# Graph attention with residual LayerNorm: nodes finished in 32 pieces inside the group loop, and a conditional extra pass

**Trace summary.** One profiled execution on the slowest core, in us unless ns is written; L12 is line 12 of the kernel. 1 busy time (PEld: TensorE's weight loads), 2 busy tenths in 40 slices (PEclk: granted clock), 3 DMA queues, 4 the chain that ended last, 5 costly groups with the idle time before them and its releaser, 6 DMA issues.

```text
span 2100.1 us, 40575 instructions
## 1 busy us (share of the span) xinstructions
PE 1807.6 (86%) x8306; PEld 1596.1 (76%) x8306; DVE 1242.1 (59%) x3444; ACT 292.0 (14%) x1331; POOL 1552.9 (74%) x1632
## 2 busy tenths in 40 slices
PE   6899988888888888888888888888888888888883
PEld 5799977777777777777777777777777777777772
DVE  6566655555555555555555555555555555555556
ACT  4211111111111111111111111111111111111104
POOL 6677777777777777777777777777777777777772
PEclk8555555555555555555555555555555555555555
DMA  6555544444544444444444444444444444444542
GB/s 226 172 144 139 142 134 132 132 134 131 134 130 134 131 134 131 135 131 134 132 134 132 133 132 133 132 133 132 131 134 131 134 131 135 131 134 130 135 130 86
DMA packets 207175, 284.26 MB, mean 135 GB/s; under 512 B 59301, under 2 KB 138890, under 8 KB 207146
## 3 DMA queue, kind: packets, MB, share of 16 engines
q0 software_dynamic: 76864, 157.00, 28.7%
q1 hardware_dynamic: 130282, 126.94, 20.7%
HBM read 272.70 MB, written 11.00 MB: 135 GB/s over the span
## 4 chain that ended last, share of the span: by engine, by line
POOL 59%; issue 21%; DMA 6%; DVE 6%; PE 5%; POOLq 1%; DVEq 1%; ACT 1%; SPq 0%; ACTq 0%
POOL kv L395 59%; DMA kv<-kv_table,idx 5%; PE banks L790 2%; PE banks L818 1%; DVE prod L541 1%; DVE msg L528 1%; PE banks L808 1%; DVE score L562 1%; DVEq L553 1%; DMA q_table<-q_parts 1%; PE banks L740 1%; DVE hot_bf L512 1%; POOLq L393 0%; POOLq L404 0%; ACT y L721 0%
## 5 line engine op out<-in xcount | busy, mean ns | idle before, releaser
L395 POOL DMA_INDIRECT kv<-kv_table,idx x1580 | 1504.3, 952 | 490.8 <-issue 404.6
L790 PE MATMUL banks<-w_all,edge 97*128 97x96 f32 x3224 | 804.4, 431 | 233.8 <-DVE prod L547 230.3
L790 PEld LDWEIGHTS banks<-w_all,edge 97*128 97x128 f32 x3224 | 719.7, 328 | 273.4 <-issue 247.3
L818 PEld LDWEIGHTS banks<-hot,msg 128*104 128x104 f32 x3224 | 657.8, 294 | 84.1 <-issue 74.8
L818 PE MATMUL banks<-hot,msg 128*104 128x32 f32 x3224 | 594.5, 349 | 6.8 <-DVE msg L528 6.8
L541 DVE TENSOR_TENSOR prod<-kv,banks 128x384 f32<-128x384 f32 x395 | 218.7, 554 | 573.4 <-DMA kv<-kv_table,idx 573.4
L808 PE MATMUL banks<-q_diag,hot_t 128*128 128x384 bf16 x1209 | 469.0, 526 | 0.9
L698 ACT ACTIVATE msg<-clipped 128x32 f32<-128x32 f32 x403 | 92.4, 229 | 1371.4 <-DVE clipped L569 1369.4
L547 DVE TENSOR_TENSOR prod<-prod,banks 128x384 f32<-128x384 f32 x403 | 223.1, 554 | 13.9
L562 DVE TENSOR_REDUCE score<-prod 128x32 f32<-128x384 f32 x403 | 219.9, 546 | 0.1
L808 PEld LDWEIGHTS banks<-q_diag,hot_t 128*128 128x128 bf16 x1209 | 161.2, 149 | 77.0 <-issue 73.5
(11 more groups left out here) (61 smaller groups left out, 237.6 us busy)
## 6 DMA issues: line engine op xcount, KB each, us to landing
edge<-in_edge_tiles SPq DMA_DIRECT2D x403, 192.0 KB, 2.6
q_diag<-q_table SPq DMA_DIRECT2D x1612, 18.0 KB
kv<-kv_table,idx POOLq DMA_INDIRECT x1580
kv_table<-kv_stage SPq DMA_DIRECT2D x10, 480.0 KB, 3.0
q_table<-q_parts SPq DMA_DIRECT2D x10, 360.0 KB, 3.6
x_buf<-in_x_tiles SPq DMA_DIRECT2D x10, 240.0 KB, 3.4
x_res<-in_x_rows SPq DMA_DIRECT2D x10, 210.0 KB
out_nodes<-y SPq DMA_DIRECT2D x10, 210.0 KB
```

The source lines that it names most:

```text
L395: nc.gpsimd.indirect_dma_start(out=kv[s][:, j, :], out_offset=None, in_=kv_table, in_offset=bass.IndirectOffsetOnAxis(ap=idx[s][:, j:j + 1 ...
L790: last = nc.tensor.matmul(e_ps[b1][:, j * DIM:(j + 1) * DIM], edge[s1][:, j * TILE:(j + 1) * TILE], w_edge, start=True, stop=True)
L818: last = nc.tensor.matmul(sum_ps[b1], msg[b1][:, j, :], hot[slot(u, -1)][:, j, :], start=(j == 0), stop=(j == GROUP_TILES - 1))
```

**Old kernel.**

- time, median of 3: 2105.34 us (2103.51 to 2106.97)
- the profiled execution: time: 2102.13 us
- the profiled execution: span: 2100.1 us
- TensorE busy: 1807.6 us, 86%
- VectorE busy: 1242.1 us, 59%
- GpSimd busy: 1552.9 us, 74%
- ScalarE busy: 292.0 us, 14%
- mean granted TensorE clock: 0.512 of full speed
- chain that ended last: POOL 59%, issue 21%, DMA 6%, DVE 6%, PE 5%

**Reference program.**

```python
# 6250 nodes, 206250 edges (100000 random ones, both ways, and one self-loop a node), sorted by dst
Q_h = (x @ Wq + bq).reshape(N, 8, 12)        # K_h, V_h alike
E = (edge_attr @ We + be).reshape(-1, 8, 12)
score = K_h[src_idx] * Q_h[dst_idx] / sqrt(12) * E
score = exp(clip(score.sum(-1, keepdims=True), -5.0, 5.0))
msg = V_h[src_idx] * score
wV = segment_sum(msg, dst_idx, num_segments=N)
Z = segment_sum(score, dst_idx, num_segments=N)
h_out = wV / (Z + 1e-06)
x = _layernorm(x + h_out.reshape(N, 96), axis=-1)
```

**Change tried.**

- Nodes are finished in 32 pieces of 190 (95 partitions x 2), one in each turn of twelve groups from the third turn on, with its steps spread over the groups 3 to 7 of the turn: VectorE copies the piece's columns of `acc`, TensorE transposes them, VectorE divides, adds x, takes the statistics and normalises, ScalarE takes the square root. SyncE loads x at group 0 of the turn and stores the piece at group 9.
- The 170 nodes left are finished after the loop, in the same manner; their x is loaded ahead of the loop.
- All of the pieces' buffers are single.
- Ahead of the loop VectorE compares the end of each piece with the first destination of the group (turn's third) that must be beyond it; if one fails, the number of passes grows by one. In each pass all pieces are computed and stored.
- The first two turns are unrolled outside the loop instead of one. Addition of x moves from GpSimd to VectorE, and normalisation from ScalarE to VectorE.

```diff
+LOOP_START = 2
...
+PIECE_PARTITIONS = 95
+PIECE_TILES = 2
+PIECE = PIECE_PARTITIONS * PIECE_TILES
+PIECES = NODES // PIECE
+REST_PARTITIONS = (NODES - PIECES * PIECE) // PIECE_TILES
+REST_HEAD = 80
+PIECE_U = 3
...
+        piece_acc = sb("piece_acc", [MSG, PIECE_TILES, PIECE_PARTITIONS])
+        piece_ends = sb("piece_ends", [P, PIECES])
+        late = sb("late", [P, PIECES])
+        late_any = sb("late_any", [P, 1])
+        high_own = sb("high_own", [P, 1])
...
-        node_ps = [banks[0:NODE_PARTITIONS, 4 * h:4 * h + 4, :].rearrange("p a b -> p (a b)")[:, 0:CHUNK * P]
-                   .rearrange("p (t d) -> p t d", d=P) for h in range(2)]
+        node_ps = banks[0:PIECE_PARTITIONS, 7, 0:PIECE_TILES * MSG].rearrange("p (t m) -> p t m", m=MSG)
...
-            for g in range(first, KV_SLOTS):
+            for g in range(first, KV_SLOTS * LOOP_START):
                 step(g // KV_SLOTS, g % KV_SLOTS)
-            with eng.Fori(1, LOOP_END) as i:
+            with eng.Fori(LOOP_START, LOOP_END) as i:
                 for u in range(KV_SLOTS):
                     step(i, u)
             for g in range(KV_SLOTS * LOOP_END, last + 1):
...
+        def piece_done(p, i, k=0):
+            return p * PIECES + i + (k - 1)
+        def has_piece(i):
+            return not isinstance(i, int) or i >= LOOP_START
...
+                def store_piece(i):
+                    first = sp.snap(PIECE * (i - LOOP_START))
+                    sp.wait_ge(normed_ready, piece_done(p, i))
+                    sp.dma_start(out[bass.ds(first, PIECE), :]
+                                 .rearrange("(p t) d -> p (t d)", t=PIECE_TILES), piece_buffers["normed"][:, :]
+                                 ).then_inc(out_written, 16)
                 def step(i, u):
+                    if has_piece(i) and u == 0:
+                        first = sp.snap(PIECE * (i - LOOP_START))
+                        count = sp.snap(piece_done(p, i))
+                        sp.wait_ge(out_written, 16 * count)
+                        sp.wait_ge(residual_read, count)
+                        sp.dma_start(piece_buffers["x_res"][:, :],
+                                     x_nodes[bass.ds(first, PIECE), :]
+                                     .rearrange("(p t) d -> p (t d)", t=PIECE_TILES)).then_inc(residual_ready, 16)
+                    if has_piece(i) and u == PIECE_U + 6:
+                        store_piece(i)
...
-            def load_residual(c):
-                h = c % NODE_BUFS
-                if c >= NODE_BUFS:
-                    sp.wait_ge(y_ready, c - NODE_BUFS + 1)
-                t = slice(CHUNK * c, CHUNK * (c + 1))
...
+                store_piece(GROUPS // KV_SLOTS)
+            rest = out[PIECES * PIECE:NODES, :].rearrange("(p t) d -> p (t d)", t=PIECE_TILES)
+            sp.wait_ge(out_written, (passes * PIECES + 1) * 16)
+            sp.wait_ge(rest_normed_ready, 1)
+            sp.dma_start(rest[0:REST_HEAD, :], rest_buffers["normed"][0:REST_HEAD, :]).then_inc(rest_written, 16)
+            sp.dma_start(rest[REST_HEAD:REST_PARTITIONS, :], rest_buffers["normed"][REST_HEAD:REST_PARTITIONS, :]
+                         ).then_inc(rest_written, 16)
+            sp.wait_ge(rest_written, 32)
...
+            link(nc.gpsimd.iota(piece_ends[:, :], [[PIECE, PIECES]], base=PIECE, channel_multiplier=0,
+                                allow_small_or_imprecise_dtypes=True))
...
-            for c in range(CHUNKS):
-                h = c % NODE_BUFS
-                pool.wait_ge(attn_ready, c + 1)
-                pool.wait_ge(residual_ready[h], 32 * (c // NODE_BUFS + 1))
...
-                nc.gpsimd.tensor_tensor(y[h][:, :, :], attn[c % 2][:, :, :], x_res[h][:, :, :],
-                                        ALU.add).then_inc(y_ready, 1)
...
-                    nc.vector.tensor_reduce(high[:, 0:1], rel[:, :], AX.X, ALU.max).then_inc(high_ready, 1)
+                    nc.vector.tensor_reduce(high_own[:, :], rel[:, :], AX.X, ALU.max)
+                    dve.wait_ge(ids_made, 5)
+                    link(nc.vector.tensor_tensor(
+                        late[:, :], piece_ends[:, :],
+                        base_f[:, KV_SLOTS * LOOP_START + PIECE_U - 1:GROUPS:KV_SLOTS], ALU.is_gt))
+                    link(nc.vector.tensor_reduce(late_any[:, :], late[:, :], AX.X, ALU.max))
+                    link(nc.vector.scalar_tensor_tensor(out=high[:, 0:1], in0=late_any[:, :], scalar=float(WINDOW),
+                                                        in1=high_own[:, :], op0=ALU.mult, op1=ALU.add))
+                    dve.sem_inc(high_ready, 1)
...
+            def add_z(buf, n):
+                return nc.vector.tensor_scalar(buf["z"][:, :, :], node_ps[0:n, :, DIM:MSG], 1e-6, None, ALU.add)
+            def invert_z(buf):
+                return nc.vector.reciprocal(buf["rz"][:, :, :], buf["z"][:, :, :])
+            def scale_sums(buf, n):
+                return nc.vector.tensor_tensor(
+                    buf["attn"][:, :].rearrange("p (t h d) -> p t h d", h=HEADS, d=HEAD_DIM),
+                    node_ps[0:n, :, 0:DIM].rearrange("p t (h d) -> p t h d", d=HEAD_DIM),
+                    buf["rz"][:, :, :].unsqueeze(3).to_broadcast([n, PIECE_TILES, HEADS, HEAD_DIM]), ALU.mult)
+            def add_residual(buf):
+                return nc.vector.tensor_tensor(buf["y"][:, :], buf["attn"][:, :], buf["x_res"][:, :], ALU.add)
+            def row_stats(buf):
+                for t in range(PIECE_TILES):
+                    last = nc.vector.bn_stats(buf["stats"][:, t, :], buf["y"][:, DIM * t:DIM * (t + 1)])
+                return last
...
+            def row_moments(buf):
+                for t in range(PIECE_TILES):
+                    last = nc.vector.bn_aggr(buf["mean_var"][:, t, :], buf["stats"][:, t, :])
+                return last
+            def normalise(buf):
+                for t in range(PIECE_TILES):
+                    last = nc.vector.tensor_scalar(buf["normed"][:, DIM * t:DIM * (t + 1)],
+                                                   buf["y"][:, DIM * t:DIM * (t + 1)],
+                                                   buf["mean_var"][:, t, 0:1], buf["rstd"][:, t:t + 1],
+                                                   ALU.subtract, ALU.mult)
+                return last
+            dve.sem_inc(node_ps_read, 1)
+            dve.sem_inc(residual_read, 1)
...
+                    if piece and u == PIECE_U + 1:
+                        dve.wait_ge(node_ps_ready, piece_done(p, i))
+                        add_z(piece_buffers, PIECE_PARTITIONS).then_inc(z_ready, 1)
+                    if piece and u == PIECE_U + 2:
+                        dve.wait_ge(residual_ready, 16 * piece_done(p, i))
+                        dve.wait_ge(node_ps_read, piece_done(p, i, 1))
+                        add_residual(piece_buffers).then_inc(residual_read, 1)
+                    if piece and u == PIECE_U + 4:
+                        dve.wait_ge(std_ready, piece_done(p, i))
+                        nc.vector.reciprocal(piece_buffers["rstd"][:, :], piece_buffers["std"][:, :]
+                                             ).then_inc(rstd_ready, 1)
...
+                        if piece and u == PIECE_U + 3:
+                            dve.wait_ge(stats_ready, piece_done(p, i))
...
+                    if piece and u == PIECE_U + 3:
+                        row_moments(piece_buffers).then_inc(mean_var_ready, 1)
+                    if piece and u == PIECE_U + 1:
+                        dve.wait_ge(z_ready, piece_done(p, i))
+                        invert_z(piece_buffers).then_inc(rz_ready, 1)
...
+                    if piece and u == PIECE_U + 1:
+                        dve.wait_ge(rz_ready, piece_done(p, i))
+                        scale_sums(piece_buffers, PIECE_PARTITIONS).then_inc(node_ps_read, 1)
+                    if piece and u == PIECE_U + 2:
+                        dve.wait_ge(residual_read, piece_done(p, i, 1))
+                        row_stats(piece_buffers).then_inc(stats_ready, 1)
+                    if piece and u == PIECE_U + 4:
+                        dve.wait_ge(rstd_ready, piece_done(p, i))
+                        normalise(piece_buffers).then_inc(normed_ready, 1)
...
+                    if piece and u == PIECE_U:
+                        dve.wait_ge(acc_done, done(p, i, u, -2))
+                        nc.vector.tensor_copy(piece_acc[:, :, :],
+                                              acc[:, bass.ds(PIECE * (i - LOOP_START), PIECE)
+                                                  ].rearrange("m (p t) -> m t p", t=PIECE_TILES)
+                                              ).then_inc(piece_ready, 1)
...
+            dve.wait_ge(rest_ps_ready, 1)
+            link_rest(add_z(rest_buffers, REST_PARTITIONS))
+            link_rest(invert_z(rest_buffers))
+            link_rest(scale_sums(rest_buffers, REST_PARTITIONS))
+            dve.wait_ge(rest_residual_ready, 32)
```

(152 more changed lines are left out.)

5 lines of the change are left out of this document (removed).

**Forecast.** The prediction took GpSimd's gather issues to pace the loop, 5.0 us per group of four, with the pieces absorbed. Removing the tail gave -41.8 + 10.5 + 1.5 + 1 = -29 to -31 us, so 2075 us, range 2069 to 2084.

**Effect.** Faster: a run takes 1.7% less time than it did.

| | before | changed |
|---|---|---|
| time, median of 4 | 2106.15 us | 2069.22 us (2067.22 to 2070.18) |
| the profiled execution: time, span | 2102.13, 2100.1 us | 2068.49, 2066.7 us |
| first gather issued | 65.5 us | 66.3 us |
| last gather issued | 2049.9 us | 2051.7 us |
| last sums added | 2058.1 us | 2059.9 us |

The ratio is 0.9826, with a 95% interval of 0.9813 to 0.9838: 36.9 us of the time.

The account below looks back on a forecast made before the run.

Parts of the forecast that it names:

- One piece sets the loop back by 4 us, below a slack of 7, so it is absorbed.: In the group loop, one piece delays twelve groups by 4 us, under TensorE's slack of 7 us, so no time is added.
- GpSimd is not free before 2066.4, so the end comes at about 2069: After the loop, GpSimd is busy until 2066.4 us after its semaphore subtraction, whatever it waits for, putting the end near 2069.
- Its own estimate of the new chain: After the loop, the 170 nodes left take about 4.5 us of computing and 3 us of store.
- 1.5 us for the last piece and 1 us ahead of the loop.: The last piece, overlapping groups 399 to 402, may leave 1.5 us; the few operations before the loop add about 1 us.
- The sum: Over the whole kernel, -41.8 + 10.5 + 1.5 + 1, given as -29 to -31 us.
- the two small terms: The 1.5 us left by the last piece and the 1 us added by operations ahead of the loop.
- ScalarE's table loads fit into its idle time.: In the loop, ScalarE's table loads for the pieces' square root fit into time when it is idle.
- The added pass: An extra pass runs only if a piece's nodes are not all behind the groups; margin near 95 nodes, so one pass.
- The way to the other side: In the loop, pieces' waits exceed the slack by 1.5 us each: 48 us against 31 saved, 2122 us; slower 0.04.

**Why the prediction was right in its direction and its mechanism, and short by 6 us.**

- **The main cause: the node stage left the end, and costs nothing in the loop.** From the last sums to the end it was 42.0 us before and 6.8 after, which is 35.2 us less; the medians differ by 36.9 us and the spans of the profiled executions by 33.4. With the 32 pieces left out altogether (their nodes not written) the kernel took 2069.95 us, against 2069.22 with them. Run behind the loop, the same pieces took 4.08 us each and the kernel 2202.29 us. So their work went into time that VectorE and TensorE spend waiting: for GpSimd's gathers, whose 1580 issues run for 1985 us from the first to the last with the pieces and without them.
- **"One piece sets the loop back by 4 us, below a slack of 7, so it is absorbed."** Absorbed it was, but both figures were off. The cost was sized over ten times too large: in the first turns, where the loop does not wait for gathers, twelve groups take 49.8 us without a piece and 50.1 with one, so a piece sets it back by 0.3 us. The slack was sized too small, as it was read from TensorE's idle time, 0.57 us a group: the same stretches show the loop's own pace, 4.15 us a group against GpSimd's 5.0, which leaves 10 us in twelve groups. With a 12.2 us stall put into each turn it came to 4.1 us a group and 11 us. Idle time understates the room because TensorE's busy time is not fixed: in the run with that stall it fell from 1808.5 to 1731.3 us with the same matmuls, whose durations line by line hardly changed (801.7 and 799.5 us for the edge projection), so that more of them overlapped.
- **The step that failed: "GpSimd is not free before 2066.4, so the end comes at about 2069".** The prediction put 10.5 us behind the last sums, for which 6.8 were measured. Its own estimate of the new chain, 7.5 us, was near; the 3 us on top of it were for GpSimd, whose lateness was put behind its semaphore subtraction and taken as a floor for the new end, whatever it came from. Neither holds. The changed kernel's end came 6.8 us after its last sums, while GpSimd's addition in the kernel before came 8.2 us after them; the new chain has no operation of GpSimd. And in the kernel before the subtraction was done at 2059.2, 7.2 us ahead of the first addition; with it moved behind the additions, the first addition still started 4.6 us after its input (5.2 before), and the time was the same (ratio 0.9997, 0.9987 to 1.0007). The delay belonged to the old stage's additions, and left with them; its cause was not tested.
- **"1.5 us for the last piece and 1 us ahead of the loop."** The last sums came 1.8 us later than before, where 2.5 were allowed. 0.8 of it is a later first gather, which varied by more than that between kernels with the same first stage (66.3 us in the changed kernel, 68.0 with the pieces left out), and 0.9 us is the loop, which is as long with the pieces left out (1985.3 and 1985.2 us from first gather to last). Neither term is shown to be a cost of the change.
- **The sum**: measured, -42.0 + 6.8 + 1.8 = -33.4, the difference of the spans. The rest of the 36.9 between the medians is mostly that the profiled execution of before, 2102.13 us, lay 4.0 us below its median. The prediction's own terms add up to -28.8, where it wrote -29 to -31 and took some 30 for its 2075. So its terms were 4.6 us short, 3.7 of them by the end and 0.7 by the two small terms, and that the rounding went the right way was luck.
- **"ScalarE's table loads fit into its idle time."** They did: at the last piece the load for the square root starts at 2052.0, the load back ends at 2054.9, and the next exponential starts at 2057.3, as soon as its input is there.
- **The added pass** did not run: 1580 gathers before and after.
- **The way to the other side** (pieces that exceed the slack) did not occur, but a nearer one exists that the prediction had not named. A stall on VectorE does not delay GpSimd through buffers (its idle time stays at 485 to 491 us in every run with a stall); it does so through what VectorE runs beside an issue. With 4 us of a one-input reduction in each piece the kernel took 17.6 us more than the changed kernel, 16.9 of them in longer gather issues, and was still 18.2 us faster than the kernel before. With 4 us of an operation with two SBUF inputs it was 56.6 us slower than the kernel before, and issues of 0.95 us lasted up to 2.78. In the change itself this came to nothing: 1505.1 us of issues with the pieces, 1505.0 without. The Trainium skill, "SBUF — State Buffer", section "Who interferes with whom", says that a VectorE instruction with two SBUF inputs contends with a GpSimd instruction that reads SBUF, and that one with a single SBUF input outside the two-port modes does not. The traces agree for a gather issue, which reads its indices `idx` from SBUF, with 2.69 and 1.76 us under the former and 0.95 under the latter. The same section reports a probe in which `tensor_tensor` did not stall a DMA; these gathers were stalled by it, and the measurement decides.

**What to carry to other kernels.**

Where one engine sets the pace of a long loop and the others wait for it, an end stage cut into pieces can move into their waits and cost nothing, even in a form that is three times dearer in the open. Size the room by the pace that the loop reaches when it is not held back (here 4.15 us against 5.0, to be read from the first groups of the trace, where the loop is still catching up with the gathers), not by one engine's idle time, and look at what the moved operations do to the pacing engine itself: with GpSimd issuing indirect DMAs, long VectorE operations with two SBUF inputs are the ones to keep out. Before a late engine is made a floor for the new end, ask whether anything at the new end waits for it.

**What the runs showed of the hardware that was not expected.**

- An indirect gather issue on GpSimd that lies beside a VectorE operation with two SBUF inputs is held until that ends, if the operation was running when the issue began, and is done 0.8 us later: 2.69 us instead of 0.95 beside a maximum of 2.15 us, 1.25 us beside a message product of 0.54 us. Of 919 issues over 1.00 us in the eight traces, 909 end 0.81 to 0.83 us after such an operation. A product with one input in SBUF and one in PSUM holds no issue (at most 0.96 us in 147 cases of the changed kernel), and neither does a reduction of 4.14 us.
- In the loop's steady state this hardly shows: 67 of 1580 issues over 1.00 us, mean 953 ns. With 4 us of stall in a turn it is 129 issues and 963 ns, with 12 us 268 and 975 ns. A likely reason, which no run tested, is that VectorE's operations are released by the gathers and so keep their phase to the issues until a stall shifts them.
- GpSimd's first elementwise operation after 1580 gathers starts 8.2 us after the last sums and 5.2 us after its first input is ready; with the semaphore subtraction moved behind it, 7.6 and 4.6 us. In both it starts 6.8 to 6.9 us after a pair of MODIFY_POOL_CONFIG instructions. That points at the pair as the cause, but no run left it out alone, and another such pair, at the start of the kernel before, is followed by its operation within 0.1 us.
